# Attention and a mixture of experts on one core: TensorE's loops written out, the router's operands exchanged, the expert counts moved behind the down product

## The chip, the cores and the metric

One core of a Trainium2 chip. The metric is the time of one execution on the device in microseconds; before the change the median of three runs is 696.43 us (695.91 to 697.2). The engines are named as in the profile: PE (TensorE, with PEld its weight loads), DVE (VectorE), ACT (ScalarE), POOL (GpSimd), SP (SyncE, which here only starts transfers).

## What is computed

Input x is [4, 1024, 256]. First an attention layer on the layer-normed x, then a feed-forward layer with 8 experts, of which each row uses the best 2, beside one shared feed-forward product:

```python
x = x + attn(layernorm(x))        # pre-norm again inside, causal softmax, and its own residual
# attn(x):  x_norm = layernorm(x) * gamma + beta;  q, k, v = x_norm @ qkv
#           out = softmax(causal(q @ k.T / 16)) @ v @ o_proj + x
h = layernorm(x)
shared = silu_mul(h @ shared_gate_up_w.T) @ shared_down_w.T * sigmoid(h @ shared_gate_w.T)
probs = softmax(h @ gate_w.T)                 # 8 experts
weights, selected = top_k(probs, 2)
combined = sum over e of w_e * (silu_mul(h @ w13[e].T) @ w2[e].T)   # inner width 176
x = x + shared + combined
```

## The kernel before, in words

All five engines have programs written by hand, joined by semaphores that only count up; `wait(engine, name, n)` makes an engine wait for count n.

**First stage, 16 slots.** A slot is 256 rows; slot s = 4 b + j is part j of batch b. Three things overlap in a slot: the attention of its own rows (`qk`, `transpose_p`, `pv`, and the q and v products of the next slot), the shared feed-forward and the routing of the rows of one slot earlier (`behind`), and the down product and the scatter of the rows of two slots earlier (`behind2`). `slot` of each engine (PE L619, ACT L862, DVE L1241, POOL L1566) fixes the order by hand. Every engine writes slots 0 to 3 straight out and then runs batches 1 to 3 as a loop with a register counter, `e.Fori(1, B)` in `slots` (L245); inside the loop a wait compares with a value in a register. A final slot handles what remains.

Products are made from f32 values that are split in two halves (hi and lo), three matmuls each (`products`, L223; its matmuls have line L226). On PE in a slot from the third on: `qk(0)`, `prefix`, `down(0)` (17 matmuls), `transpose_p(0)` where j < 2, `down(1)`, `transpose_y`, `transpose_x`, `transpose_p(0)` where j >= 2, `qk(1)`, `pv(0)`, `logits`, then the six gate/up units with `transpose_p(1)`, `q_proj`, `pv(1)` and `v_proj` among them.

**Routing.** `logits` multiplies each 128 rows' transposed activations (stationary) by the router's 20 and 10 columns (moving), eight matmuls of 20 or 10 columns (L529, L531). DVE's `route_a` and the 17 steps of `route_b` find the two best experts; the last makes the mask and the running counts `cum`. `prefix` (L535) counts with two small matmuls how many rows before each row go to the same expert, into the bank `t_banks[0]` that `down(0)` writes next, so `down(0)` of a slot with j >= 2 waits for `prefix_read`, DVE's first instruction of `route_c` (L1186, tile dd). `route_c` gives the destination rows, and POOL's `scatter` (L1534) writes the activations there with four indirect transfers. On POOL a slot is `y_pow`, `y_lo`, `scatter`, `x_lo`, then `h_lo` of units 0 to 3, `x_pow`, `h_lo` of unit 4. DVE's `unit_b(u)` (L1206, tile h) waits until `h_lo(u - 2)` has run, since their f32 buffer has two places; PE's `unit(u)` waits for `unit_b(u - 2)`.

**Second stage, 72 blocks** of 128 sorted rows: `expert_gu`, `rows_T` of two blocks on, `inner_T` of the block before, `expert_down` of two before, 17 matmuls or transposes in all. PE writes 12 blocks out, runs 48 in a loop of 12 at a time and writes the last 12 out; before each piece it reads the blocks' expert numbers into registers (`experts_of`, L714, 12 values at the start and 16 at each of the five later pieces). The weights' address then comes from a register. SP, ACT, DVE and POOL have loops of their own here. Last, DVE adds the two experts' parts to the rows.

## Time and profile before

| | |
|---|---|
| median of three runs | 696.43 us (695.91 to 697.2) |
| the profiled execution, its own time | 698.47 us |
| its span, first to last instruction | 696.7 us |
| mean granted clock of PE | 0.928 of 2.4 GHz |
| PE busy | 578.3 us, 83% |
| DVE busy | 515.2 us, 74% |
| POOL, ACT busy | 315.5 us, 293.0 us |
| slots 0 to 15 | about 20 to 455 us |
| last slot and tables | 455 to 494 us |
| expert blocks on PE | 494 to 652 us |
| adding the parts | to 696.7 us |

Times inside the trace count from the span's start. In a row of a timeline the first two numbers are start and length of a run of alike instructions, `x12` is how many, and brackets at the end give the idle time before it and what ended that. "issue" means that no releaser is seen: the engine's sequencer was busy, with a jump or with register loads. A busy PE is not PE at its peak, and modelled ends of matmuls overlap the next start.

### The profile page before, as it was taken

Reading aid. Unit: us, or ns where it says so; the run is one execution under the profiler, and the core shown is the slowest. Engines: PE = TensorE matmul, PEld = TensorE weight load, DVE = VectorE, ACT = ScalarE, POOL = GpSimd, SP = SyncE. Lnnn points to the kernel's source line nnn. Section 1 sums busy time; section 2 is a strip of 40 time slices with the busy share of each in tenths; the row PEclk is TensorE's granted clock in tenths of the full one; section 3 lists DMA queues with packets and bytes.
Section 4 is the critical chain, followed back from the end, with each engine's and each line's share of the span. In section 5 each row is a group of like instructions: output and inputs, shape, how many; then the busy total and the mean of one; then the engine's idle time right before and its main releaser. Section 6 shows DMA issues by size and latency. Waiting matters only on the chain.

```text
span 696.7 us, 16195 instructions
## 1 busy us (share of the span) xinstructions
PE 578.3 (83%) x4501; PEld 547.5 (79%) x4502; DVE 515.2 (74%) x1747; ACT 293.0 (42%) x696; POOL 315.5 (45%) x444
## 2 busy tenths in 40 slices
PE   4667989899999798999888999975699999999500
PEld 3567989889899798999888999975588898898400
DVE  5558686888887678977768878765477787787566
ACT  3434444445435244454334444442245554455200
POOL 7123443445634355445345445457355555555500
PEclk9779999999999899999999999997899999999855
DMA  7421311011101021011020110213354555554298
GB/s 226 139 68 29 97 57 62 29 34 62 61 2 63 4 62 61 1 62 61 4 63 17 47 61 30 71 50 120 106 152 146 160 151 151 151 156 140 85 357 343
DMA packets 45047, 65.19 MB, mean 94 GB/s; under 512 B 6192, under 2 KB 31792, under 8 KB 44848
## 3 DMA queue, kind: packets, MB, share of 16 engines
q1 hardware_dynamic: 36144, 42.20, 20.9%
q0 software_dynamic: 6528, 17.90, 7.1%
q10 hardware_dynamic: 2304, 4.20, 1.6%
q8 instruction: 38, 0.62, 0.4%
q14 instruction: 33, 0.27, 0.2%
HBM read 35.88 MB, written 29.45 MB: 94 GB/s over the span
## 4 chain that ended last, share of the span: by engine, by line
PE 56%; DVE 17%; issue 11%; POOL 6%; DMA 5%; ACT 2%; SPq 2%; DVEq 0%; POOLq 0%; ACTq 0%
PE bank L226 22%; PE probsT L226 16%; PE scores L226 5%; DMA cx<-exp_tab 3%; PE bank L710 2%; PE scores L679 2%; POOL row_tab L1545 2%; PE bank L699 2%; PE probsT L515 2%; DVE h L1216 1%; POOL hT L1531 1%; PE bank L501 1%; PE probsT L476 1%; PE bank L490 1%; DVE x L1076 1%
## 5 line engine op out<-in xcount | busy, mean ns | idle before, releaser
L226 PE MATMUL bank<-yT,wG 128*128 128x256 f32 x1056 | 138.0, 287 | 2.3 <-DVE h L1216 2.0
L226 PEld LDWEIGHTS bank<-yT,wG 128*128 128x128 f32 x1056 | 130.5, 193 | 3.9 <-issue 2.3
L1531 POOL TENSOR_TENSOR hT<-h,hT 128x256 fp32r<-128x256 f32 x80 | 59.6, 746 | 108.4 <-ACT hT L849 108.3
L226 PE MATMUL probsT<-wE,rT 128*128 x432 | 82.8, 328 | 6.8 <-issue 6.8
L1640 POOL DMA_INDIRECT exp_tab<-eo,rows x72 | 70.9, 984 | 31.0 <-issue 26.8
L226 PE MATMUL probsT<-wS,hT 128*128 128x256 f32 x480 | 71.0, 305 | 15.0 <-DVE dd L1186 10.4
L226 PEld LDWEIGHTS probsT<-wS,hT 128*128 128x128 f32 x480 | 65.9, 210 | 16.2 <-issue 12.7
L226 PEld LDWEIGHTS probsT<-wE,rT 128*128 128x128 f32 x432 | 69.4, 191 | 8.1 <-issue 8.1
L1545 POOL DMA_INDIRECT row_tab<-y,di x64 | 67.0, 1047 | 18.3 <-issue 18.1
L226 PE MATMUL scores<-xT,qT 128*128 128x512 f32 (+2 forms) x288 | 63.7, 367 | 8.5 <-issue 8.5
L849 ACT ACTIVATE hT<-h 128x256 fp32r<-128x256 f32 x96 | 40.0, 416 | 61.8 <-DVE h L1216 61.4
L226 PEld LDWEIGHTS scores<-xT,qT 128*128 128x128 f32 x288 | 50.0, 200 | 14.9 <-issue 9.1
L226 PE MATMUL bank<-vp,pT 128*128 128x256 f32 x432 | 58.0, 286 | 1.5 <-DVE pT L1058 1.5
L226 PEld LDWEIGHTS bank<-vp,pT 128*128 128x128 f32 x432 | 54.9, 194 | 2.1 <-DVE pT L1058 1.7
L954 ACT ACTIVATE eth<-probsT 128x176 f32<-128x176 f32 x72 | 22.8, 317 | 74.7 <-PE probsT L226 74.7
L1203 DVE SCALAR_TENSOR_TENSOR th<-th,bank 128x256 f32<-128x256 f32 x96 | 40.0, 417 | 18.5 <-ACT th L838 17.5
L838 ACT ACTIVATE th<-bank 128x256 f32<-128x256 f32 x96 | 36.5, 380 | 36.9 <-PE bank L226 36.0
L944 ACT ACTIVATE rT<-scores 128x512 fp32r<-128x512 f16 x72 | 43.0, 598 | 11.3 <-PE scores L679 11.1
L1216 DVE SCALAR_TENSOR_TENSOR h<-th,bank 128x256 f32<-128x256 f32 x96 | 40.5, 422 | 7.7 <-POOL hT L1531 4.0
L226 PE MATMUL bank<-w2s,ehT 128*128 x216 | 43.4, 309 | 0.6 <-DVE ehT L1443 0.2
L1433 DVE SCALAR_TENSOR_TENSOR eth<-eth,probsT 128x176 f32<-128x176 f32 x72 | 24.3, 337 | 23.7 <-ACT eth L954 16.6
L1454 DVE TENSOR_SCALAR eo<-bank,rows 128x256 f32<-128x256 f32 x72 | 34.8, 484 | 6.0 <-DMA xs_tab<-x 3.2
(174 smaller groups left out, 1194.6 us busy)
## 6 DMA issues: line engine op xcount, KB each, us to landing
rows<-row_tab SPq DMA_DIRECT2D x72, 129.0 KB, 2.1
cx<-exp_tab SPq DMA_DIRECT2D x32, 256.0 KB, 5.1
x_in<-x SPq DMA_DIRECT2D x18, 256.0 KB, 3.2
xs_tab<-x SPq DMA_DIRECT2D x16, 256.0 KB, 2.2
acc<-xs_tab SPq DMA_DIRECT2D x16, 256.0 KB
out<-acc ACTq DMA_DIRECT2D x16, 256.0 KB, 5.2
stage<-w SPq DMA_DIRECT2D x8, 352.0 KB, 4.0
stage<-wgu SPq DMA_DIRECT2D x4, 352.0 KB, 5.9
```

Source lines behind the costliest of these rows:

```text
L226: ins = pe.matmul(dst, lhs(a), rhs(b), start=first and n == 0, stop=last and n == 2)
L838: act.activation(th[0:m, u % 2, :], g_banks[u % 2][0:m, 0:256], ACT.Tanh, scale=0.5).then_inc(sem("th_done"), 1)
L849: act.activation(hT[q0:P, 0, u, :], h32[q0:P, u % 2, :], ACT.Copy).then_inc(sem("hhi_done"), 1)
L944: act.activation(rT[:, v, :, :, :].rearrange("p h k n -> p (h k n)"), banks[v].bitcast(f16)[:, 0:512], ACT.Copy, scale=1.0 / UP).then_inc( ...
L954: act.activation(eth[:, u % 2, :], banks[2 + u % 2][:, 0:FE], ACT.Tanh, scale=0.5).then_inc(sem("eth_done"), 1)
L1203: stt(a, th[0:m, u % 2, :], 1.0, g_banks[u % 2][0:m, 0:256], ALU.add, ALU.mult).then_inc(sem("ha_done"), 1)
L1216: stt(h32[P - m:P, u % 2, :], a, 0.5, up, ALU.mult, ALU.mult).then_inc(sem("h_done"), 1)
L1433: stt(eth[:, u % 2, :], eth[:, u % 2, :], 1.0, g[:, 0:FE], ALU.add, ALU.mult).then_inc(sem("ea_done"), 1)
L1454: ts(eo[:, r % EO, :], banks[6 + r % 2][:, 0:D], rows[:, r, :].bitcast(f32)[:, D + 1:D + 2], None, ALU.mult).then_inc(sem("eo_done"), 1)
L1531: pool.tensor_tensor(hT[:, 1, u, :], h32[:, u % 2, :], hT[:, 0, u, :].bitcast(f32), ALU.subtract).then_inc(sem("hlo_done"), 1)
L1545: pool.indirect_dma_start(out=row_tab, out_offset=bass.IndirectOffsetOnAxis(ap=di[:, par, k, t:t + 1], axis=0), in_=y16[:, par, k, t, :].b ...
L1640: pool.indirect_dma_start(out=exp_tab, out_offset=bass.IndirectOffsetOnAxis(ap=rows[:, u, :].bitcast(i32)[:, D:D + 1], axis=0), in_=eo[:, ...
```

## The change

PE's two loops are gone: all 16 slots and all 72 blocks are written out, with constants in the waits. The expert numbers are read 12 at a time, inside the stream, behind `expert_gu` of the second last block of each twelve; the first twelve are read before the first `rows_T`. The router's weights become the stationary operand: two matmuls with 20 and two with 10 stationary columns and 256 moving columns give the logits transposed, ACT copies them out of the bank (`copy_lgT`), and two transposes turn them back behind `unit(0)`. The prefix goes behind `down(1)`, into bank `g_banks[1]`; `down(0)` no longer waits for `prefix_read`, and `unit(1)` now does. DVE's `route_c` moves behind the second `shared_sum` and `route_a` behind `attended(0)`; ACT's `unit_tanh(0)` goes ahead of `route_acts`; on POOL `x_lo` goes ahead of `scatter`. The other engines keep their loops. Headings name the function where line numbers are left out:

```diff
+    lgT = place("lgT", [P, 2 * P], f32)
...
+    def prefix_out(b, j):
+
+        at_end = isinstance(b, int) and b == B and j == 1
+        return (t_banks[0] if at_end else g_banks[1])[:, 0:2 * NE]
...
@@ down, transpose_p (PE)
-                if j >= 2 and t == 0:
-                    wait(pe, "prefix_read", p + 1)
...
-                    wait(pe, "prefix_read", b * SLOTS + j - 1)
@@ logits, transpose_logits, prefix, unit (PE)
+                for k in range(KD):
+                    pe.matmul(x_bank[0:20, 256:512], wR[:, k, :, :].rearrange("p h n -> p (h n)"), yT[:, 0, k, :],
+                              start=k == 0, stop=False)
+                for k in range(KD):
+                    ins = pe.matmul(x_bank[0:10, 256:512], wR[:, k, 0, :], yT[:, 1, k, :],
+                                    start=False, stop=k == KD - 1)
+                ins.then_inc(sem("lgT_done"), 1)
+
+            def transpose_logits(b, j):
+
+                wait(pe, "lgT_copied", b * SLOTS + j)
                 for t in range(2):
-                    for k in range(KD):
-                        pe.matmul(x_bank[:, t * 20:(t + 1) * 20], yT[:, 0, k, t * P:(t + 1) * P],
-                                  wR[:, k, :, :].rearrange("p h n -> p (h n)"), start=k == 0, stop=False)
-                        ins = pe.matmul(x_bank[:, t * 20:t * 20 + 10], yT[:, 1, k, t * P:(t + 1) * P],
-                                        wR[:, k, 0, :], start=False, stop=k == KD - 1)
+                    ins = pe.transpose(x_bank[:, t * P:(t + 1) * P], lgT[:, t * P:(t + 1) * P], identf[:, :])
...
+                    wait(pe, "h_done", UNITS * (p + 1))
+                dst = prefix_out(b, j)
...
+                if u == 1:
+                    wait(pe, "prefix_read", p)
@@ slot and its callers (PE)
                 if behind2:
-                    prefix(b, j)
                     down(b, j, 0)
                 if not last and j < 2:
                     transpose_p(b, j, 0)
                 if behind2:
                     down(b, j, 1)
+                    prefix(b, j)
...
                     unit(b, j, 0)
+                    transpose_logits(b, j)
                     unit(b, j, 1)
...
-            slots(pe, slot)
+            for b in range(B):
+                for j in range(SLOTS):
+                    slot(b, j)
@@ the expert blocks (PE)
...
-            rows_T(0, 0, 0)
-            rows_T(1, 1, 0)
-            steps(0, 0, RING, [None] * AHEAD + [*experts_of(0, RING)])
-            with pe.Fori(1, NBLK // RING - 1) as i:
-                steps(i * RING, i, RING, experts_of(i * RING - AHEAD, RING + AHEAD))
-            steps(NBLK - RING, NBLK // RING - 1, RING + 2, experts_of(NBLK - RING - AHEAD, RING + AHEAD))
+            experts = [*experts_of(0, RING)]
+            rows_T(0, 0, 0)
+            rows_T(1, 1, 0)
+            for n in range(NBLK + 2):
+                if n < NBLK:
+                    expert_gu(n, n % RING, experts[n])
+                if n % RING == RING - 2 and n + 2 < NBLK:
+                    experts += experts_of(n + 2, RING)
...
@@ ACT
+            def copy_lgT(b, j):
+
+                wait(act, "lgT_done", b * SLOTS + j)
+                act.activation(lgT[0:20, :], x_bank[0:20, 256:512], ACT.Copy).then_inc(sem("lgT_copied"), 1)
...
                 if behind:
+                    copy_lgT(b, j)
+                    unit_tanh(b, j, 0)
                     route_acts(b, j)
-                    unit_tanh(b, j, 0)
                     unit_tanh(b, j, 1)
@@ DVE slot
-                if behind2 and j >= 2:
-                    route_c(b, j)
                 if behind:
                     y_norm(b, j)
                 row_max(b, j, 0)
-                if behind2 and j < 2:
-                    route_c(b, j)
...
                     shared_sum(b, j, 1)
+                    route_c(b, j)
...
+                attended(b, j, 0)
                 if behind:
                     route_a(b, j)
-                attended(b, j, 0)
@@ POOL slot
+                x_lo(b, j)
                 if behind2:
                     scatter(b, j)
-                x_lo(b, j)
```

Two places show the moves. PE at the start of slot 2; probsT is the pair of banks `t_banks`, wS the shared down weights, hT the inner activations, y_61 the activations that `transpose_y` turns. Before:

```order
L455 MATMUL scores<-mask,identr 128x256
L543 MATMUL probsT<-mk,upper 128x16 [waits pTlo_done,mask_done]
L544 MATMUL probsT<-cum,ones 128x16
L226 MATMUL probsT<-wS,hT 128x256 [waits pTlo_done,prefix_read,hlast_done,hlo_done]
L226 MATMUL probsT<-wS,hT 128x256 x14
L476 MATMUL probsT<-wS,hT 128x256 x2
L226 MATMUL probsT<-wS,hT 128x256 [waits pTlo_done,hlast_done,hlo_done]
L226 MATMUL probsT<-wS,hT 128x256 x14
L476 MATMUL probsT<-wS,hT 128x256 x2
L490 MATMUL bank<-ident_72,y_61 128x128 [waits y16lo_done,h_done]
```

And the same place after the change:

```order
L227 MATMUL probsT<-wS,hT 128x256 [waits pTlo_done,hlast_done,hlo_done]
L227 MATMUL probsT<-wS,hT 128x256 x14
L480 MATMUL probsT<-wS,hT 128x256 x2
L227 MATMUL probsT<-wS,hT 128x256 [waits pTlo_done,hlast_done,hlo_done]
L227 MATMUL probsT<-wS,hT 128x256 x14
L480 MATMUL probsT<-wS,hT 128x256 x2
L555 MATMUL bank<-mk,upper 128x16 [waits h_done,mask_done]
L556 MATMUL bank<-cum,ones 128x16
L494 MATMUL bank<-ident_72,y_61 128x128 [waits y16lo_done,h_done]
```

The two small prefix matmuls stand behind both down products, and the wait for `prefix_read` is gone from the first of them.

POOL in a slot of its loop; row_tab<-y_61,di is the scatter, xT<-xg,xT is `x_lo`, hT<-h_64,hT is `h_lo`. Before:

```order
L1524 TENSOR_TENSOR y_61<-ny,y_61 128x2x256 [waits y16hi_done]
L1542 TENSOR_TENSOR idle<-half 128x2 [waits idle_done,rows_ready,dest_done]
L1545 DMA row_tab<-y_61,di 34816x258 x4
L1509 TENSOR_TENSOR xT<-xg,xT 128x2x256 [waits xhi_done]
L207 ISA
L1531 TENSOR_TENSOR hT<-h_64,hT 128x256 [waits hhi_done]
```

After:

```order
L1538 TENSOR_TENSOR y_61<-ny,y_61 128x2x256 [waits y16hi_done]
L1523 TENSOR_TENSOR xT<-xg,xT 128x2x256 [waits xhi_done]
L1556 TENSOR_TENSOR idle<-half 128x2 [waits idle_done,rows_ready,dest_done]
L1559 DMA row_tab<-y_61,di 34816x258 x4
L208 ISA
L1545 TENSOR_TENSOR hT<-h_64,hT 128x256 [waits hhi_done]
```

The scatter now starts behind `x_lo`, and so behind its wait for ACT, and stands directly ahead of the first `h_lo`.

## Rows read from the trace of the kernel before

**Rows 1.** The page: busy time, share of span, instructions of PE; the chain by engine.

```profile
PE 578.3 (83%) x4501; PEld 547.5 (79%) x4502; DVE 515.2 (74%) x1747; ACT 293.0 (42%) x696; POOL 315.5 (45%) x444
...
PE 56%; DVE 17%; issue 11%; POOL 6%; DMA 5%; ACT 2%; SPq 2%; DVEq 0%; POOLq 0%; ACTq 0%
```

**Rows 2.** Two stretches: us, busy (xcount) of PE, PEld, DVE, ACT, POOL, granted clock, DMA share, GB/s.

```profile
385.00:420.00 35.00, 33.95 (x282) 32.96 (x281) 28.58 (x108) 16.56 (x40) 15.84 (x20) 1.00 0.13 44
241.00:244.50 3.50, 3.50 (x19) 3.50 (x19) 1.76 (x8) 0.76 (x3) 1.87 (x3) 0.51 0.02 5
```

**Rows 3.** Waits of PE between 125 and 455 us: us in total, times, longest.

```profile
PE scores L226 <- issue: 8.5, 4, 2.7
...
PE probsT L226 <- DVE dd L1186: 4.2, 6, 1.1
```

**Rows 4.** PE in order of time at the first jump back of its loop.

```profile
236.78 0.50 PE L226 MATMUL scores<-xT,qT 128*128 128x256 f32 x2 [1.55 <-issue]
239.98 1.01 PE L226 MATMUL scores<-xT,qT 128*128 128x256 f32 x4 [2.70 <-issue]
...
241.12 3.50 PE L226 MATMUL probsT<-wS,hT 128*128 128x256 f32 x15
...
244.72 2.03 PE L226 MATMUL probsT<-wS,hT 128*128 128x256 f32 x15
...
249.64 0.25 PE L529 MATMUL bank<-wR,yT 128*128 128x20 f32 x1 [0.57 <-ACT xg L805]
...
250.53 3.05 PE L226 MATMUL bank<-yT,wG 128*128 128x256 f32 x24
```

**Rows 5.** DVE, then ACT in order of time at the same jump.

```profile
239.20 0.69 DVE L1041 TENSOR_TENSOR vp<-bank,vp 128x512 fp32r<-128x512 f32 x1 [2.91 <-issue]
...
241.24 0.29 DVE L1048 TENSOR_REDUCE rmax<-scores 128x1 f32<-128x128 f32 x1 [0.71 <-PE scores L455]
...
241.84 0.37 ACT L758 ACTIVATE p<-scores,nmax 128x128 f32<-128x128 f32 x1 [0.54 <-DVE nmax L1050]
```

**Rows 6.** PE in order of time where it enters its loop.

```profile
133.58 0.33 PE L515 MATMUL probsT<-identf,p 128*128 128x128 f32 x1 [2.01 <-ACT p L758]
...
139.69 0.25 PE L529 MATMUL bank<-wR,yT 128*128 128x20 f32 x1
```

**Rows 7.** PE in order of time in slots 2 and 3.

```profile
69.21 2.61 PE L226 MATMUL probsT<-wS,hT 128*128 128x256 f32 x15 [3.57 <-DVE dd L1186]
...
74.83 0.62 PE L490 MATMUL bank<-ident,y 128*128 128x128 f16 x8
...
99.95 2.62 PE L226 MATMUL probsT<-wS,hT 128*128 128x256 f32 x15 [2.60 <-DVE dd L1186]
```

**Rows 8.** DVE in order of time at the start of slot 2.

```profile
68.30 0.68 DVE L1041 TENSOR_TENSOR vp<-bank,vp 128x512 fp32r<-128x512 f32 x1
```

**Rows 9.** Groups by line: busy us, mean ns of one, idle before and its releasers.

```profile
L1545 POOL DMA_INDIRECT row_tab<-y,di x64 | 67.0, 1047 | 18.3 <-issue 18.1
...
L1524 POOL TENSOR_TENSOR y<-ny,y 128x512 f16<-128x512 f32 x16 | 18.6, 1166 | 40.8 <-ACT y L773 40.8
```

**Rows 10.** POOL in order of time in slot 4.

```profile
140.29 1.29 POOL L1509 TENSOR_TENSOR xT<-xg,xT 128x512 fp32r<-128x512 f32 x1 [0.17 <-ACT xT L816]
144.50 0.74 POOL L1531 TENSOR_TENSOR hT<-h,hT 128x256 fp32r<-128x256 f32 x1 [2.92 <-ACT hT L849]
```

**Rows 11.** DVE in slot 4: the gate product of unit 2.

```profile
146.62 0.42 DVE L1216 SCALAR_TENSOR_TENSOR h<-th,bank 128x256 f32<-128x256 f32 x1
```

**Rows 12.** Waits of PE between 455 and 665 us.

```profile
PE probsT L226 <- issue: 6.8, 6, 1.3
```

**Rows 13.** PE in order of time where it enters the loop over expert blocks.

```profile
519.83 1.12 PE L226 MATMUL probsT<-wE,rT 128*128 x6
...
521.84 1.11 PE L226 MATMUL probsT<-wE,rT 128*128 x6
...
525.11 1.23 PE L226 MATMUL probsT<-wE,rT 128*128 x6 [1.10 <-issue]
```

More of the change, by code:

```diff
@@ L538, in prefix @@
                 wait(pe, "mask_done", p + 1)
-                wait(pe, "pTlo_done", chunks_before(*((B, 0) if b == B else (b, j)), 0) if isinstance(b, int)
-                     else chunks_before(b, j, 0))
-                dst = t_banks[0][:, 0:2 * NE]
+                if isinstance(b, int) and (b, j) == (B, 1):
+                    wait(pe, "pTlo_done", chunks_before(B, 0, 0))
+                else:
+                    wait(pe, "h_done", UNITS * (p + 1))
+                dst = prefix_out(b, j)
                 pe.matmul(dst, upper[:, :], mk[:, :, :].rearrange("p t e -> p (t e)"), start=True, stop=False)
@@ L719, in experts_of @@
                 return values
-            def steps(first, m, count, experts):
-                for u in range(count):
-                    n = first + u
-                    known = isinstance(n, int)
-                    if not known or n < NBLK:
-                        expert_gu(n, u % RING, experts[u + AHEAD])
-                    if not known or n + 2 < NBLK:
-                        rows_T(n + 2, (u + 2) % RING, m + (u + 2) // RING)
-                    if not known or 0 <= n - 1 < NBLK:
-                        inner_T(n - 1, (u - 1) % RING)
-                    if known and n == 2:
-                        pe.wait_ge(sem("w_split"), NW)
-                    if not known or 0 <= n - 2 < NBLK:
-                        expert_down(n - 2, (u - 2) % RING, experts[u + AHEAD - 2])
             pe.wait_ge(sem("xs_done"), 2 * NP)
             pe.wait_ge(sem("table_done"), 1)
+            experts = [*experts_of(0, RING)]
             rows_T(0, 0, 0)
             rows_T(1, 1, 0)
-            steps(0, 0, RING, [None] * AHEAD + [*experts_of(0, RING)])
-            with pe.Fori(1, NBLK // RING - 1) as i:
-                steps(i * RING, i, RING, experts_of(i * RING - AHEAD, RING + AHEAD))
-            steps(NBLK - RING, NBLK // RING - 1, RING + 2, experts_of(NBLK - RING - AHEAD, RING + AHEAD))
+            for n in range(NBLK + 2):
[3 more added lines that the diff above has]
+                    experts += experts_of(n + 2, RING)
+                if n + 2 < NBLK:
+                    rows_T(n + 2, (n + 2) % RING, (n + 2) // RING)
+                if 0 <= n - 1 < NBLK:
+                    inner_T(n - 1, (n - 1) % RING)
+                if n == 2:
+                    pe.wait_ge(sem("w_split"), NW)
+                if n >= 2:
+                    expert_down(n - 2, (n - 2) % RING, experts[n - 2])
         @block.scalar
@@ L1127, in route_a @@
                 wait(dve, "mask_done", p)
-                parts = x_bank[:, 0:40].rearrange("p (t h n) -> p t h n", t=2, h=2)
+                parts = x_bank[:, 0:2 * P].rearrange("p (t n) -> p t n", t=2)[:, :, 0:20].rearrange(
+                    "p t (h n) -> p t h n", h=2)
                 dve.tensor_copy(lg[:, :, :], parts[:, :, 1, :]).then_inc(sem("logits_half"), 1)
@@ L1185, in route_c @@
                 wait(dve, "prefix_done", p + 1)
-                tt(dd[:, :, :], t_banks[0][:, 0:2 * NE].rearrange("p (t e) -> p t e", t=2), eoff[:, :, :], ALU.add
+                tt(dd[:, :, :], prefix_out(b, j).rearrange("p (t e) -> p t e", t=2), eoff[:, :, :], ALU.add
                    ).then_inc(sem("prefix_read"), 1)
@@ L1268, in slot @@
                 ffn_turn(s, 4, 6)
+                attended(b, j, 0)
                 if behind:
                     route_a(b, j)
-                attended(b, j, 0)
-                if behind:
                     for u in range(2):
@@ L1364, in final_slot @@
                 y_norm(B, 0)
-                route_c(B, 0)
                 v_lo(B, -1)
@@ L1369, in final_slot @@
                 shared_sum(B, 0, 1)
+                route_c(B, 0)
                 route_a(B, 0)
@@ L1393, in final_slot @@
                 shared_sum(B, 1, 1)
+            dve.memset(lgT[:, :], 0.0)
             dve.memset(half[:, :], -0.5)
```

## The prediction, made before the changed kernel had run

> **What bounds the kernel now.** I read the page first: PE is busy for 83% of the span, and the chain that ended last is PE for 56% of it [rows 1]. Then the windows: in a full stretch of 35 us PE works 33.95 us at full clock, while DVE has 28.58 [rows 2]. So in most slots PE sets the time, and what can be won lies in its few gaps. The list of its waits names them: between 125 and 455 us it stood 8.5 us for "issue" in four pieces and 4.2 us for DVE's dd in six [rows 3]. The timelines show where each gap lies and what else is late there; those are the terms below. The sum is made against the profiled execution's own 698.47 us (span 696.7), 2.04 above the median of 696.43; I subtract the same sum from the median. About 0.2% (1.4 us) is what a measurement of this kernel can tell from no change.
>
> **The jumps in the slots.** PE's loop jumps back twice. At the first jump PE has 1.55 and 2.70 us of issue idle, and the down product behind it takes 3.50 us for 15 matmuls, where the next takes 2.03 [rows 4]; the granted clock is 0.51 of 2.4 GHz there, the lower level of 1.2 [rows 2]. Written out, PE has no jump. But DVE keeps its own at the same moment: `v_lo` starts at 239.20 after 2.91 us of issue, and the row maximum then had only 0.71 us to spare for PE's late scores; ACT's exponential began at 241.84 [rows 5]. `transpose_p(0)` needs that exponential. With PE on time, scores and `down(0)` would be done near 238.2, and PE would wait until about 241.9 for the exponential. The second down product would start there instead of at 244.72 [rows 4]: 2.8 us won. Part goes back through the clock. Where PE enters the loop it stood 2.01 us for the same exponential, and from there to the router it needed 139.69 - 133.58 = 6.11 us [rows 6]; after the jump the way from the down product to the router took 249.64 - 244.72 - 0.57 = 4.35 us [rows 4]. I charge 1.8 us for that and count 1.0 for each of two jumps: **-2.0**. Bounds: 0 (clock and DVE take all) and -8.5 (all the issue time goes).
>
> The Trainium skill (Runtime: NRT & Kernel Launch, section Instruction fetch mechanics) says that a taken branch whose target is outside the loaded window stops the engine for a fetch, and prefers unrolling. The gaps of PE and DVE at the jump agree with it; by that rule alone this term would be -8.5, and DVE's rows are why I don't take it.
>
> Constants in place of registers in the waits I cost at nothing: matmuls hide the sequencer, and the first twelve expert blocks, which have constants already, follow each other as those of the loop do.
>
> **The prefix behind the down product.** In slots 2 and 3 PE stood 3.57 and 2.60 us for dd; `transpose_y` of slot 2 came at 74.83 [rows 7]. DVE was late because three weight splits stand ahead of `v_lo` at 68.30 [rows 8]. Now the down products run at once. Next late is `transpose_y`: it needs `v_lo` (ends 68.98), DVE's norm (about 0.7), ACT's copy (0.6), POOL's 1.17 [rows 9] and handovers, about 71.7, so 3.1 us earlier than now, with 1.9 us of standing left in slot 2. Slot 3 is alike, another 3.1. For a clock that may fall in the new stand I take 1.4 off: **-4.8**. Bounds -2 and -6.2. In the loop the six waits go [rows 3], since PE still has both down products to do when DVE's norm is made: **-4.2**, with 0 as the other bound. In the last slot POOL's weight splits cover a gain, so nothing there; without that cover it would be some 0.8.
>
> **The router.** Its eight small matmuls take (250.53 - 249.64) = 0.89 us; 24 matmuls of 256 columns take 3.05, 0.12 each and 0.11 without the last one's end [rows 4]. Now four of those and two transposes taken at the same 0.11 are 0.66. 0.23 us in the 11 slots that PE sets: **-2.6**. In the others DVE hides it; bounds 0 and -3.6. New is the chain of logits, ACT's copy (0.4, behind the second exponential) and the transposes, with the 12 matmuls of `unit(0)` as cover, about 1.4 us. At j = 1 `route_c` delays the second row maximum by nearly a microsecond, and the cover is just used up: **+0.6** for all batches. ACT's 16 copies cost nothing: it is 42% busy [rows 1].
>
> **POOL, where time goes back.** A scatter is four transfers of 1.05 us with 0.3 between them, 5.4 us with its first instruction [rows 9]. In slot 4 `x_lo` ran from 140.29, and the first `h_lo` then waited 2.92 us for ACT until 144.50 [rows 10]. Now the scatter begins at about 141.6 and ends at 147.0, `h_lo(0)` at 147.8. DVE's product of unit 2, which waits for it, began at 146.62 [rows 11]: 1.3 us late. At j = 0 DVE sets when the next slot starts, so this passes on; at j = 1 the same sum gives 0.25; at j = 2 and 3 there is slack of 1 to 2 us. Three batches: **+4.7**. Bounds 0 and +8.
>
> **The expert blocks.** A block starts every 2.01 us (519.83 to 521.84); the one at 525.11 comes after 3.27 us, with 1.10 of issue idle [rows 13]. PE stood 6.8 us in six such pieces [rows 12], of which I put 0.6 to the twelve loads at the start. Entry, jumps and exit cost nearly the same (the longest 1.3), so it is the 16 register loads, not the jump. Now 12 loads come five times, behind `expert_gu`, whose matmuls are queued by then. I expect 0.5 of standing in place of 1.24: **-3.7**. Bounds: -1.5 (12 loads for 16) and -6.2 (all hidden). The start's own 0.6 is swallowed by a wait for DMA. The Trainium skill (same page and section) gives about 200 ns for each register loaded; by that 12 loads take 2.4 us and this term is near 0. The gap of 1.10 us for 16 speaks against it.
>
> **Sum:** -2.0 - 4.8 - 4.2 - 2.6 + 0.6 + 4.7 - 3.7 = -12.0. So 686.5 for such a profiled execution, and **684.4** for the median.
>
> **The rivals.** A, the gaps go and nothing comes back: the clock stays up at the jumps (-5.6 for both), the loads are hidden (-6.2), the first batch gives -6.2, POOL's lateness is absorbed (0): -5.6 - 6.2 - 4.2 - 2.6 + 0.6 - 6.2 = -24.2, or 672.2. For it: PE is the busiest engine. Against it: DVE at the jump and POOL in slot 4. B, the gaps only change their names: clock and DVE take all at the jumps (0), the loads give -1.5, POOL costs 6, the rest as forecast: -6.5, or 689.9. For it: the stand of 2.01 us at the loop's entry, where no jump is to blame. C, slower: the scatter, which now also waits for the later `route_c`, starts d us after `x_lo` has ended. In the six loop slots with j = 0 and 1 the kernel loses 1.0 + d, in eight others d - 1.2. The gains without the POOL term are 16.7, so it decides at 6 + 6d + 8(d - 1.2) = 16.7, d = 1.45; at d = 3 it costs 38.4 and the time is 718. Against it: `route_c` has its input early, and its five short steps mostly end before `x_lo`. D, the long straight program stops for its code: one stop of 2.7 us per slot would give 684.4 + 43 = 728. Against it: the first batch is written out already and PE has no such issue gap in it.
>
> **How the numbers follow.** Forecast case, 679 to 687: 0.57. A, below 679: 0.16. B, 687 to 694: 0.19. C 0.03 and D 0.02, slower. No change that can be told: 0.03. The range 674 to 691 leaves out the far parts of A and B and the rest, 2 in 10. Faster by over 0.2%: 0.92; within 0.2%: 0.03; slower: 0.05.
>
> **What would show it.** In the profile of the changed kernel: no issue idle on PE at the two jumps, but 3 to 4 us for ACT's p, and DVE's 2.9 us still there; no wait for dd; in slot 2 a wait of `transpose_y` for POOL's y of about 1.9; 32 more transposes and 64 fewer small matmuls; at j = 0 POOL's first `h_lo` directly behind the scatter, and DVE's h waiting for it; five gaps of about half a microsecond in the expert blocks. Issue gaps spread over the straight stretches, or a wait for ACT's copy of the logits in every slot, would prove it wrong.

## The result, and the profile after

The changed kernel takes 683.95 us (median of 4 runs, 683.02 to 685.92) where the kernel before, on the same chip, takes 696.17 (4 runs, 695.2 to 697.2): a ratio of 0.9828, 95% interval 0.9802 to 0.9854, 12.2 us less. The forecast was 684.4, with a range of 674 to 691. Executions of one kernel differ by some us: one kernel below took from 682.8 us, with a mean granted clock of 0.942, to 691.0 us with 0.919. The profiled execution of the changed kernel took 685.92 us, 2.0 above its median, its span 684.1.

The page, the lines of [rows 1]:

```profile
PE 575.4 (84%) x4469; PEld 543.7 (79%) x4469; DVE 511.4 (75%) x1748; ACT 299.1 (44%) x712; POOL 312.0 (46%) x444
...
PE 45%; issue 18%; DVE 16%; POOL 11%; DMA 5%; ACT 3%; SPq 2%; DVEq 0%; POOLq 0%; ACTq 0%
```

PE has 32 instructions and 2.9 us of work less. The chain goes over POOL for 11% now, 6% before: the scatter lies on it.

Waits of PE between 125 and 455 us (us in total, times, longest), as [rows 3]:

```profile
PE probsT L518 <- ACT p L768: 11.2, 5, 3.6
PE probsT L227 <- issue: 6.5, 6, 1.9
PE bank L227 <- DVE h L1233: 2.0, 6, 0.4
PE probsT L518 <- issue: 1.4, 3, 0.5
```

The 8.5 us of issue ahead of scores are gone and so are the six waits for dd. In their place stand ACT's p, and an "issue" of 6.5 us which is a wait for DVE, as the views of slot 4 tell.

PE in order of time at the change of batch where its loop used to jump, as [rows 4]; then DVE and ACT there, as [rows 5]; then the window with the granted clock (the column after POOL's), as [rows 2]:

```profile
231.71 0.39 PE L480 MATMUL probsT<-wS,hT 128*128 128x256 f32 x2
235.67 0.47 PE L518 MATMUL probsT<-identf,p 128*128 128x128 f32 x1 [3.57 <-ACT p L768]
235.88 3.24 PE L227 MATMUL probsT<-wS,hT 128*128 128x256 f32 x15
```

```profile
233.18 0.69 DVE L1057 TENSOR_TENSOR vp<-bank,vp 128x512 fp32r<-128x512 f32 x1 [2.86 <-issue]
...
234.64 0.63 ACT L783 ACTIVATE y<-ny 128x512 f16<-128x512 f32 x1 [4.75 <-DVE ny L1115]
235.18 0.35 ACT L768 ACTIVATE p<-scores,nmax 128x128 f32<-128x128 f32 x1
```

```profile
235.90:239.00 3.10, 3.10 (x17) 3.10 (x17) 1.82 (x5) 0.28 (x1) 0.61 (x1) 0.56 0.00 0
```

This is the step that the prediction described. PE has no issue gap, DVE keeps its 2.86 us, ACT gets its input late, PE stands 3.57 us, and after that stand the down product takes 3.24 us at a granted clock of 0.56.

Slots 2 and 3 and the entry of the old loop, as [rows 6, 7]:

```profile
69.43 0.61 PE L494 MATMUL bank<-ident,y 128*128 128x128 f16 x8 [1.70 <-POOL y L1538]
...
71.17 1.13 PE L518 MATMUL probsT<-identf,p 128*128 128x128 f32 x5 [0.64 <-issue]
...
99.20 0.61 PE L494 MATMUL bank<-ident,y 128*128 128x128 f16 x8 [0.95 <-POOL y L1538]
...
127.87 0.33 PE L518 MATMUL probsT<-identf,p 128*128 128x128 f32 x1 [2.74 <-ACT p L768]
```

POOL in slot 4, as [rows 10]; DVE there, as [rows 11]; and PE at the start of slot 5 with the DVE instruction that it waits for:

```profile
134.70 1.32 POOL L1523 TENSOR_TENSOR xT<-xg,xT 128x512 fp32r<-128x512 f32 x1 [6.00 <-ACT xT L831]
135.97 0.20 POOL L1556 TENSOR_TENSOR idle<-half 128x2 f32<-128x2 f32 x1
...
140.21 0.96 POOL L1559 DMA_INDIRECT row_tab<-y,di  x1 [0.31 <-issue]
141.20 1.44 POOL L1545 TENSOR_TENSOR hT<-h,hT 128x256 fp32r<-128x256 f32 x2
```

```profile
141.98 0.42 DVE L1233 SCALAR_TENSOR_TENSOR h<-th,bank 128x256 f32<-128x256 f32 x1 [0.94 <-POOL hT L1545]
...
149.94 0.42 DVE L1240 TENSOR_TENSOR hT<-h,hT 64x256 fp32r<-64x256 f32 x1
```

```profile
150.46 2.01 PE L227 MATMUL probsT<-wS,hT 128*128 128x256 f32 x15 [1.94 <-issue]
```

The first h_lo runs directly behind the scatter and DVE waits 0.94 us for it. DVE then ends slot 4 late: its last hT is done at 150.36, and PE's down product, which reads it, starts 0.10 later. The 1.94 us called "issue" are this wait. All six such pieces are this wait: three of 1.94 us at j = 1 of batches 1 to 3, and three of 0.23 one slot later, where hT ends at 175.83 and PE starts at 175.93. In the kernel before the same wait took 0.4 us, three times, and the profile named DVE for it.

The expert blocks, as [rows 13], first where twelve register loads stand behind the gate product at 513.52, then the start of the stage on PE, DVE and SP:

```profile
511.50 1.11 PE L227 MATMUL probsT<-wE,rT 128*128 x6
...
513.52 1.11 PE L227 MATMUL probsT<-wE,rT 128*128 x6
...
515.64 1.16 PE L227 MATMUL probsT<-wE,rT 128*128 x6
```

```profile
500.61 0.44 PE L716 MATMUL bank<-identf,eh 128*128 128x128 f32 x2 [2.91 <-DVE eh L1450]
```

```profile
499.45 0.48 DVE L1468 TENSOR_SCALAR eo<-bank,rows 128x256 f32<-128x256 f32 x1 [4.74 <-DMA xs_tab<-x]
```

```profile
483.59 13.25 SPq L398 DMA_DIRECT2D rows<-row_tab  x12
496.88 0.43 SPq L372 DMA_DIRECT2D xs_tab<-x  x1
```

No issue gap is left; the step over the loads is 2.12 us against 2.02 ahead of it, where there were gaps of 1.10 to 1.33. At the five places the steps are 2.12, 2.09, 2.15, 2.28 and 2.34 us, 0.9 over the usual 2.01 in all; before, the five were 3.27 to 3.51, 7.0 over it. But DVE's first eo waits for the store of the last pair's x, which SP issues behind twelve loads of rows, and PE stands 2.91 us for that. The kernel before had this wait too: 3.20 us of DVE and 1.43 of PE.

**Where the time went, by landmarks.** PE's transpose_y cuts the slots. Its first one came at 42.17 us before and at 40.30 after. The kernels below whose code up to there is that of before have it between 39.96 and 40.23 or at 42.35, so I take these 1.87 us for the start's own spread and for no part of the change. From there to the last transpose_y the time fell from 417.56 to 410.88, 6.7 us; from the seventh expert block's gate product to the end of the span from 184.9 to 178.6, 6.3 us. Between, from the first rows_T to that block, it rose from 17.3 to 19.9 with the wait of 2.91 us just shown, behind which the granted clock fell to 0.66. Two kernels below with the same code up to there (loads ahead, loads twice) stood 2.32 and 1.83 us there, kept the clock at 1.00 and took 17.8 and 17.4, and three kernels with other slots took 18.9 to 19.2. So the rise is 0.1 to 2.5 us, by the execution.

### The profile page after: what moved, and what is told of

It reads as the page before. It is cut to its first block, busy times and chain, and to the rows that moved or that the text cites. A ratio compares the mean times of both kernels' runs of the same rounds, so it can differ in the third digit from the quotient of the medians.

```text
span 684.1 us, 15965 instructions
## 1 busy us (share of the span) xinstructions
PE 575.4 (84%) x4469; PEld 543.7 (79%) x4469; DVE 511.4 (75%) x1748; ACT 299.1 (44%) x712; POOL 312.0 (46%) x444
## 4 chain that ended last, share of the span: by engine, by line
PE 45%; issue 18%; DVE 16%; POOL 11%; DMA 5%; ACT 3%; SPq 2%; DVEq 0%; POOLq 0%; ACTq 0%
PE bank L227 17%; PE probsT L227 12%; PE scores L227 4%; POOL row_tab L1559 3%; DMA cx<-exp_tab 3%; PE scores L696 2%; PE bank L727 2%; POOL hT L1545 2%; PE bank L716 2%; PE probsT L518 2%; DVE h L1233 2%; POOL y L1538 2%; POOL r L1531 1%; DVE st L1015 1%; DVE ny L1115 1%
## 5 line engine op out<-in xcount | busy, mean ns | idle before, releaser
L227 PE MATMUL bank<-yT,wG 128*128 128x256 f32 x1056 | 141.2, 287 | 3.3 <-DVE h L1233 3.3
L227 PEld LDWEIGHTS bank<-yT,wG 128*128 128x128 f32 x1056 | 132.0, 193 | 6.8 <-issue 6.3
L1559 POOL DMA_INDIRECT row_tab<-y,di x64 | 63.6, 994 | 17.2 <-issue 17.1
L1523 POOL TENSOR_TENSOR xT<-xg,xT 128x512 fp32r<-128x512 f32 x17 | 22.2, 1304 | 96.5 <-ACT xT L831 96.5
L1220 DVE SCALAR_TENSOR_TENSOR th<-th,bank 128x256 f32<-128x256 f32 x96 | 39.7, 413 | 13.3 <-ACT th L853 12.7
L518 PE MATMUL probsT<-identf,p 128*128 128x128 f32 x144 | 23.2, 290 | 20.6 <-ACT p L768 18.0
```

Source lines behind the costliest of these rows:

```text
L227: ins = pe.matmul(dst, lhs(a), rhs(b), start=first and n == 0, stop=last and n == 2)
L518: ins = pe.transpose(probsT[:, kb * P:(kb + 1) * P], p32[:, kb * P:(kb + 1) * P], identf[:, :])
L1220: stt(a, th[0:m, u % 2, :], 1.0, g_banks[u % 2][0:m, 0:256], ALU.add, ALU.mult).then_inc(sem("ha_done"), 1)
L1523: pool.tensor_tensor(xT[:, 1, :, c:c + 2 * P], xg[:, :, :], xT[:, 0, :, c:c + 2 * P].bitcast(f32), ALU.subtract).then_inc(sem("xlo_done"), 1)
L1559: pool.indirect_dma_start(out=row_tab, out_offset=bass.IndirectOffsetOnAxis(ap=di[:, par, k, t:t + 1], axis=0), in_=y16[:, par, k, t, :].b ...
```

## The experiments

Each was timed beside the kernel before, which had medians of 696.5 to 697.9. By the intervals a difference to it is known to within 1.3 to 2.4 us; a difference between two of the kernels below has the uncertainty of both.

### The four parts, each alone on the kernel before

**Slots of PE written out.**

```diff
-            slots(pe, slot)
+            for b in range(B):
+                for j in range(SLOTS):
+                    slot(b, j)
```

> The kernel before with PE's sixteen slots alone written out; prefix, router and expert blocks are those of before. My theory (only half of the issue time is PE's own, DVE's jump and ACT's exponential hold the rest): 1 us less for each of the two jumps, so 694.2 against a median of 696.2; in the two places the issue gaps of PE are replaced by 3 to 4 us for ACT's p. Rival A (PE's jump was the whole of it): 5.6 to 8.5 us less, 688 to 690.5. Rival B (clock and DVE take all of it): no change within 0.2%.

Measured: 695.28 against 696.51, ratio 0.9982 (0.9964 to 1.0001), 1.2 us less. PE and then DVE at the change of batch:

```profile
239.87 0.48 PE L515 MATMUL probsT<-identf,p 128*128 128x128 f32 x1 [3.22 <-ACT p L760]
240.08 3.54 PE L226 MATMUL probsT<-wS,hT 128*128 128x256 f32 x15
...
243.85 1.08 PE L490 MATMUL bank<-ident,y 128*128 128x128 f16 x8
```

```profile
237.37 0.69 DVE L1043 TENSOR_TENSOR vp<-bank,vp 128x512 fp32r<-128x512 f32 x1 [2.89 <-issue]
```

The issue gaps became a wait for ACT's p. The two stretches from transpose_y to transpose_y over the changes of batch fell from 67.98 to 66.02 us, 2.0; the two that follow rose by 0.5 and 0.6, since PE is still at a lower clock at 243.85 (0.73 granted from 243.8 to 247, 0.90 there before): 0.9 us net for the 2.0 of the forecast. Rival A, with 5.6 us or more, is out; the interval still allows nothing at all (rival B), and it allows the 2.0.

**Expert blocks written out.** The last part of the change alone.

```diff
+            for n in range(NBLK + 2):
+                if n < NBLK:
+                    expert_gu(n, n % RING, experts[n])
+                if n % RING == RING - 2 and n + 2 < NBLK:
+                    experts += experts_of(n + 2, RING)
...
-            with pe.Fori(1, NBLK // RING - 1) as i:
```

> The kernel before with its expert blocks alone as in the change: written out, twelve register loads five times and behind expert_gu; the slots are those of before. If the loads are hidden behind queued matmuls and the blocks start every 2.01 us throughout: 6.2 us less, 690.0 against 696.2. My prediction's term (half a microsecond stays at each place): 3.7 less, 692.5. If the gap belongs to the number of loads and not to their place (12 for 16): 1.5 less, 694.7.

Measured: 690.11, ratio 0.9903 (0.988 to 0.9927), 6.4 us less. From the seventh block to the end it takes 178.3 us (184.9 before). The loads are hidden but for 0.1 to 0.2 us at each place (steps of 2.12 to 2.23).

**Prefix behind the down product**, with route_c and x_lo in their new places.

```diff
-                    prefix(b, j)
                     down(b, j, 0)
...
                     down(b, j, 1)
+                    prefix(b, j)
...
-                if behind2:
-                    scatter(b, j)
                 x_lo(b, j)
+                if behind2:
+                    scatter(b, j)
```

> The kernel before with the prefix behind the second down product in a bank of its own, DVE's route_c behind the shared sums, and POOL's x_lo ahead of the scatter; loops, router and expert blocks are those of before. My terms: -4.8 (slots 2 and 3) - 4.2 (six dd waits) + 4.7 (scatter ahead of h_lo) = -4.3, so 691.9 against 696.2. Rival A (POOL's lateness is absorbed): 9.0 less, 687.2. Rival B (clock or POOL take it): 1 us less or nothing, 695 to 696.

Measured: 693.05, ratio 0.9951 (0.9926 to 0.9976), 3.5 us less. By landmarks (stretches between one transpose_y of PE and the next, us):

```
stretch from slot     1      2      3    4+8+12  5+9+13  6+10+14   7+11     15
before              32.66  30.74  30.84   72.71   73.72    81.26   67.98  27.65
slots written out   32.52  30.71  31.02   73.88   73.84    81.26   66.02  27.67
prefix              29.40  30.00  32.21   75.07   71.61    81.02   66.46  27.10
router              32.33  30.49  30.10   72.21   73.37    80.98   68.29  27.42
the change          29.13  29.77  31.69   76.14   71.67    80.94   64.64  26.90
loads ahead         28.11  28.50  31.04   75.99   71.63    80.94   64.67  26.81
loads twice         29.43  28.52  32.36   75.84   71.63    81.01   65.04  26.82
scatter first       28.42  28.18  31.03   75.24   72.63    81.05   64.50  26.82
scatter in pieces   28.85  29.88  32.11   73.37   71.04    81.03   64.56  27.11
DVE written out     28.91  29.77  31.60   75.29   70.09    80.47   56.87  26.89
```

Rows: the kernel; columns: the slot or slots in which the stretch begins, added up; what changed at the start of slot 2 shows in the stretch from slot 1. The rows "the change", "loads ahead" and "loads twice" are of the same code in the slots (the last two kernels differ in the expert blocks only, see below), so they show how far such a number can be trusted: to 0.4 us at most in the columns from slot 4 on, but 3 us over the first three stretches together, 90.59, 87.65 and 90.31. In all three PE stood about 1.7 us for y in slot 2 and 2.74 for p ahead of slot 4. What differs is where the granted clock fell (it stands behind POOL's column), for instance in slot 2 and at the start of slot 4. First the change, then loads ahead:

```profile
70.00:80.00 10.00, 9.36 (x61) 8.49 (x61) 5.73 (x22) 5.09 (x10) 4.61 (x5) 0.83 0.19 63
120.00:131.00 11.00, 8.26 (x66) 7.92 (x65) 8.19 (x27) 3.74 (x8) 2.70 (x4) 0.93 0.01 2
```

```profile
70.00:80.00 10.00, 10.00 (x80) 9.61 (x81) 7.16 (x29) 6.18 (x16) 5.83 (x7) 1.00 0.20 68
120.00:131.00 11.00, 7.68 (x70) 7.14 (x69) 8.74 (x31) 5.65 (x12) 1.86 (x2) 1.00 0.10 29
```

In the one trace of the prefix alone slot 2 gave 3.3 us, slot 3 only 0.7, and 1.4 of that came back ahead of slot 4; with the spread just shown this trace can't price the first batch closer than about 3 us. The stretches from slots 4, 8 and 12, in which POOL is late, grew by 2.4 in all; those after them gave 2.1.

**Router stationary.**

```diff
+                    pe.matmul(x_bank[0:20, 256:512], wR[:, k, :, :].rearrange("p h n -> p (h n)"), yT[:, 0, k, :],
+                              start=k == 0, stop=False)
...
+            def transpose_logits(b, j):
+                wait(pe, "lgT_copied", b * SLOTS + j)
```

> The kernel before with the router's weights stationary, the logits copied by ACT and transposed back, ACT's tanh and DVE's attended ahead of the routing; all else is that of before. My terms: -2.6 + 0.6 = -2.0, so 694.2 against 696.2. If DVE sets the time in the slots wherever it matters: within 0.5 us of before. If the chain through ACT's copy costs more than its cover of twelve matmuls (1.4 us): slower by 0.5 to 1 us in each slot with j = 1 and more, 698 to 704.

Measured: 694.92, ratio 0.9971 (0.9954 to 0.9989), 1.6 us less. The landmarks give 0.3 to 0.7 us in each of the first slots, and from slot 4 on 1.0 in all, about 0.1 a slot; the stretches at the jumps gave nothing.

The four sum to 1.2 + 6.4 + 3.5 + 1.6 = 12.7 us; the change gives 12.2. Within their intervals, which together allow some 3 us either way, the parts add.

### What hides the register loads

**Loads ahead of the gate product**, in the changed kernel.

```diff
-                if n < NBLK:
-                    expert_gu(n, n % RING, experts[n])
                 if n % RING == RING - 2 and n + 2 < NBLK:
                     experts += experts_of(n + 2, RING)
+                if n < NBLK:
+                    expert_gu(n, n % RING, experts[n])
```

> The changed kernel with its twelve register loads ahead of expert_gu instead of behind it, where the loop of before had its sixteen; number of loads and everything else unchanged. If the place is what hides them: five issue gaps of about 0.8 us (12/16 of 1.10), so 4 us more than the changed kernel, 688 against 684. If the jump made the gaps and not the loads: no gap and no change within 0.2%.

**The same, loaded twice.**

```diff
                     experts += experts_of(n + 2, RING)
+                    again += experts_of(n + 2, RING)
...
-                    expert_down(n - 2, (n - 2) % RING, experts[n - 2])
+                    expert_down(n - 2, (n - 2) % RING, again[n - 2])
```

> The changed kernel with its register loads ahead of expert_gu and each of the five groups loaded twice, 24 in place of 12; the second set serves expert_down. With 12 loads there the step between blocks was 2.69 instead of 2.01, 0.68 us more; the kernel before had 16 loads there and at its entry 3.27, 1.26 us more. If a register load costs t on PE's sequencer and queued matmuls hide the first part, t = (1.26 - 0.68)/4 = 0.145, and 24 loads give steps of 2.01 + 0.68 + 12 x 0.145 = 4.4 us: 8.7 us more in all than with 12, about 695. If loads cost nothing of their own and a group has one fixed start: steps of 2.7 to 3.4 and at most 3.4 us more, 687 to 690. If each load costs 0.2: steps of 5.1, 12 us more, 699.

Measured: 687.02 (ratio 0.9877, 0.9847 to 0.9907) and 692.86 (0.9942, 0.9922 to 0.9962). PE at the first group with 12 loads, then with 24:

```profile
506.15 1.11 PE L227 MATMUL probsT<-wE,rT 128*128 x6
...
508.84 1.23 PE L227 MATMUL probsT<-wE,rT 128*128 x6 [0.52 <-DVE eh L1450]
```

```profile
508.83 1.11 PE L227 MATMUL probsT<-wE,rT 128*128 x6
...
512.56 1.22 PE L227 MATMUL probsT<-wE,rT 128*128 x6 [1.56 <-issue]
```

The steps are 2.69 and 3.73 us: 12 more loads cost 1.04, 0.087 each, while the first 12 cost only 0.68 over the usual 2.01. Over the five places the 60 added loads cost 4.9 us, 0.08 each. So, if all loads cost the same, a load takes about 0.09 us, and matmuls already queued cover the first four or so (an estimate: 0.68 is the price of eight); my expectations of 0.145 and of 0.2 each are both too high. At 0.09, the 16 loads of before would cost 0.68 + 4 x 0.087 = 1.03 by themselves, against 1.26 read at the loop's entry, 1.37 to 1.50 at its three jumps and 1.44 at its exit: what the jump adds to the entry is only some 0.2 us there. Behind the gate product the same 12 loads cost 0.1 to 0.3: place matters more than number. The first step of 2.69 is 0.57 above the changed kernel's 2.12, the five together 2.5 us, and the medians differ by 3; the name "DVE eh" for these gaps is the profile's, though the twelve loads alone were moved.

### What came back

**Scatter ahead of x_lo again**, in the changed kernel.

```diff
-                x_lo(b, j)
                 if behind2:
                     scatter(b, j)
+                x_lo(b, j)
```

> The changed kernel with POOL's scatter ahead of x_lo again. In slot 4 of the changed kernel the destinations are written by 132.75 and x_lo waits for ACT until 134.70, so POOL stands; with the scatter first it runs from 132.9 to 138.2, x_lo to 139.5, still ahead of PE's q_proj at 141.3, and the first h_lo ends at 140.3 instead of 141.9. My theory now: DVE's wait of 0.94 us for POOL at j = 0 goes, 1 to 3 us less than the changed kernel (681 to 683 against 684). Rival (x_lo 3.3 us later holds PE's q_proj or the chain into the next slot): 1 us or more per slot, 690 to 700. Third: nothing that can be told.

Measured: 683.92, ratio 0.9821 (0.9788 to 0.9855): no difference to the changed kernel that can be told. The stretches from slots 4, 8 and 12 took 75.24 us instead of 76.14, those after them 72.63 instead of 71.67. My theory got its gain where it looked and lost it one slot later. From slot 4 on the two kernels took 320.2 and 320.3 us. That POOL does x_lo first is worth nothing that shows. (The first three stretches, 3 us shorter here, are so in "loads ahead" too, and say nothing of the scatter.)

**Scatter in pieces.**

```diff
                 if behind2:
-                    scatter(b, j)
+                    scatter(b, j, (0, 1))
                 if behind:
                     for u in range(UNITS - 2):
                         h_lo(b, j, u)
+                        if behind2 and u < 2:
+                            scatter(b, j, (2 + u,))
```

> The changed kernel with POOL's scatter in pieces behind x_lo: two transfers, h_lo(0), one transfer, h_lo(1), one transfer, h_lo(2), h_lo(3). The first h_lo ends at 139.4 instead of 141.9 in slot 4, so DVE's 0.94 us for POOL at j = 0 is gone. If POOL's lateness costs 1.3 us at j = 0 and 0.25 at j = 1 as my prediction had it: 4.7 us less at most, and by the 0.94 read in the changed kernel's trace about 3 (681 against 684). If it is absorbed later in the slot: nothing that can be told.

Measured: 681.75, ratio 0.9791 (0.9763 to 0.9818), 2.2 us less than the change by the medians; the two intervals overlap, so the landmarks have to decide. POOL in slot 4:

```profile
137.87 0.96 POOL L1559 DMA_INDIRECT row_tab<-y,di  x1 [0.30 <-issue]
139.10 0.74 POOL L1545 TENSOR_TENSOR hT<-h,hT 128x256 fp32r<-128x256 f32 x1 [0.27 <-ACT hT L864]
140.00 0.98 POOL L1559 DMA_INDIRECT row_tab<-y,di  x1 [0.16 <-issue]
```

The first h_lo ends at 139.84 instead of about 141.9. The stretches from slots 4, 8 and 12 fall from 76.14 to 73.37, 0.9 each, and those after them by 0.2 each, where three traces of the same code differ by 0.3 us in the sum of three stretches at most: POOL's lateness at j = 0 was real.

**DVE's slots written out**, in the changed kernel.

```diff
-            slots(dve, slot)
+            for b in range(B):
+                for j in range(SLOTS):
+                    slot(b, j)
```

> The changed kernel with DVE's sixteen slots written out as well; ACT, POOL and SP keep their loops. DVE stood 2.86 us for issue at its jump (v_lo at 233.18), and PE then 3.57 and 3.52 us for ACT's p. If DVE's jump makes that wait: v_lo and the row maximum about 2 us earlier, PE's wait down to 1.0 to 1.5 us, 3 to 5 us less in all for the two jumps (679 to 681 against 684). If ACT's own jump is next late: 0 to 1.5 us less. If DVE's longer straight code stops for instructions elsewhere: more time than the changed kernel.

Measured: 673.89, ratio 0.9667 (0.9641 to 0.9693), 10 us less than the change, two to three times what I had expected (3 to 5). DVE and PE at the change of batch, and PE's clock in the down product:

```profile
229.20 0.69 DVE L1057 TENSOR_TENSOR vp<-bank,vp 128x512 fp32r<-128x512 f32 x1
```

```profile
232.00 0.33 PE L518 MATMUL probsT<-identf,p 128*128 128x128 f32 x1 [0.91 <-ACT p L768]
232.21 2.02 PE L227 MATMUL probsT<-wS,hT 128*128 128x256 f32 x15
```

```profile
232.20:234.10 1.90, 1.90 (x17) 1.90 (x17) 1.39 (x5) 0.28 (x1) 0.64 (x1) 1.00 0.00 0
```

DVE does not stop, PE waits 0.91 instead of 3.57, and the product takes 2.02 instead of 3.24, at full clock. That is 3.9 us, and the two stretches over the changes of batch give 64.64 - 56.87 = 7.8. So DVE's jumps held back what the change had taken from PE's. From the kernel before these two stretches fell by 67.98 - 56.87 = 11.1 us, more than the 8.5 of issue; the down product behind each jump, 3.50 us before and 2.02 now, is most of the rest. DVE's slots written out with PE's loop kept was not run, so how the 11.1 divide between the two engines depends on the order in which they are changed. The other 3 us or so lie in the slots between; the stretches from slots 5, 9 and 13 are 0.5 us shorter each. Why is open: constants in place of registers in DVE's waits, which came with the same edit, are one candidate, not tested by itself.

**All engines' slots written out**, in the changed kernel (the same edit on SP, ACT, DVE and POOL).

> The changed kernel with the sixteen slots of all engines written out: SP, ACT, DVE and POOL as well as PE. With DVE's alone written out it took 673.9; its trace has PE waiting 12.8 us for ACT's p in nine pieces against 18.0 in eight. If ACT and POOL had their jumps inside waits that they have anyway (ACT works 44% of the span, POOL 46%): 673 to 674.5, no difference from DVE's alone. If ACT's jump now sets the wait for p at the two places: 1 to 3 us less, 671 to 673. If five long programs stop for instructions: above 675.

Measured: 672.95, ratio 0.9669 (0.9642 to 0.9696): no difference from DVE's alone that can be told.

### A faster kernel

DVE written out, the scatter in pieces, and on SP the last store of x among the loads of rows:

```diff
             for u in range(RING):
                 load_rows(u, u, 0)
-            store_xs(B, 1)
+                if u == 3:
+                    store_xs(B, 1)
```

> The changed kernel with DVE's slots written out, POOL's scatter in pieces among its h_lo, and on SP the store of the last pair's x (xs_tab) behind the fourth load of rows instead of behind the twelfth, where DVE's first eo waited 4.7 us for it and PE 2.9 us for eh. If the three gains add: 673.9 - 2.2 (scatter) - 2 to 3.5 (store) = 668 to 670. If DVE, written out, has taken up what the scatter delayed: 670 to 672. If DVE's wait only moves to the next load: 671.5 to 673.

Measured: 667.45 us (665.29 to 668.84), ratio 0.9576 (0.955 to 0.9601), 29.1 us less than the kernel before and 16.5 less than the change, about the sum of the three gains (668 to 670 had been expected of it). SP and DVE at the start of the expert blocks:

```profile
469.99 3.71 SPq L398 DMA_DIRECT2D rows<-row_tab  x4
473.75 0.43 SPq L372 DMA_DIRECT2D xs_tab<-x  x1
```

```profile
481.44 0.48 DVE L1471 TENSOR_SCALAR eo<-bank,rows 128x256 f32<-128x256 f32 x1
```

DVE's first eo waits for nothing. From the first rows_T to the seventh block it is 15.05 us, against 19.06 with DVE written out alone: 4.0 us by the store in these two traces. The kernels with the store behind twelve loads spread from 17.2 to 19.9 there, and the next one, with the store moved too, took 15.7, so 1.5 to 4.8 us is what can be said.

With the other engines written out as well:

> As the version with DVE's slots, the scatter and the store of the last x changed (667.5 against 696.6 of the kernel before), with the slots of SP, ACT and POOL written out as well. If the other engines' jumps lie inside waits that they have anyway: no difference that can be told, 666.5 to 668.5. If ACT's jump is what PE waits for at the two places in which the batch changes: 1 to 2 us less, 665.5 to 666.5. If the longer programs stop for instructions: above 669.

Measured: 668.07, ratio 0.9582 (0.9557 to 0.9607): no difference that can be told.

## Why the prediction was right

The sum was -12.0 and the measured change -12.2, but errors of opposite sign stand in that agreement, and its closeness is luck. The expert blocks gave more than forecast, and the other three parts less by their medians. Only the error of the expert blocks is outside its interval (5.1 to 8.4 us less, for 3.7); the forecasts of the other three lie inside theirs.

- **Jumps, -2.0:** alone -1.2 by the medians. The mechanism is as told (3.22 and 3.57 us of waiting for p, a granted clock of 0.56 behind it, DVE's 2.86 of issue), and the run with DVE written out shows the 7.8 us that it withheld. By landmarks 2.0 us came and 1.1 went back through the clock. Near the mark, since that return was charged.
- **Prefix and POOL, -4.8 - 4.2 + 4.7 = -4.3:** alone -3.5 (-1.7 to -5.2). "Slot 3 is alike, another 3.1" was too much in every trace: the stands there fell by 1.0 us (a wait of 0.95 for y and 0.64 of issue ahead of transpose_p in place of 2.60), and the stretch by 0.7 to 1.0 with the prefix alone and in the change, by 2.2 in the two other traces of the change's slots. Behind it PE stood 2.74 for p at the loop's entry where it had stood 2.01 [rows 6]. DVE sets that point: v_lo starts at 125.38, directly behind two weight splits of 1.69 us together, and the row maximum for that p at 126.62, while PE's scores had ended at 123.1 (trace of the change). So PE's earlier arrival buys nothing there; this last slot of the batch had been costed at no loss without naming who sets it. Over the first batch 94.24 us became 91.61 with the prefix alone, -2.6 for my -4.8, but with a spread of 3 us between traces of one code that isn't shown to be wrong. From slot 4 on the sum had -4.2 + 4.7 = +0.5, and the trace of the prefix alone has -2.1: there the loss was overestimated. POOL's lateness was forecast at 1.3 for each j = 0 and 0.25 for each j = 1, 4.7 in all; the scatter in pieces returned 0.9 and 0.2, by landmarks 3.2 us from slot 4 on and by the medians 2.2.
  What the first wait in slot 2 would be was read well: 1.70 for POOL's y, where 1.9 stood in the forecast.
- **Router, -2.6 + 0.6 = -2.0:** alone -1.6, by landmarks from slot 4 on -1.0. The copy of the logits never became a standing wait of a slot: in the trace of the router alone PE stood 0.3 us for it, once.
- **Expert blocks, -3.7:** alone -6.4. This is the term that was mis-sized. I had taken 0.5 of standing at each of five places, from the thought that loads behind queued matmuls are covered in part. They cost 0.1 to 0.3, 0.9 in all. The bound of -6.2 was near the truth.
- **The start of the expert stage**, which I had not costed, took back 2.5 us in the profiled execution of the change, and 0.1 to 0.5 in the two other traces with the same code up to there: PE waits for a store that SP's queue orders behind twelve loads, 2.91, 2.32 and 1.83 us where it had been 1.43.

On the loads, the Trainium skill (Runtime: NRT & Kernel Launch, section Instruction fetch mechanics) gives about 200 ns per register, for a load that the same page describes as one from HBM. The loads here read a table in SBUF, and the two runs give 87 ns for them, so the figure doesn't carry over. I had read [rows 13] as speaking against it by dividing the gap, which leaves out what the queued matmuls cover; the conclusion held, the reason did not. The same section's rule on taken branches accounts for more than I allowed: of the 8.5 us that this term would be by the rule alone, some 7.8 appeared only once both engines on the path were written out. That the engines stop for a fetch no trace here shows, and PE's jump over expert blocks added only some 0.2.

The rivals: A's 672.2 was its own list of what would happen if nothing came back; loads hidden was right in it, the clock at the jumps was not, and its 6.2 for the first batch was reached in one of the three traces of the change's slots (6.6, router included) and missed in the other two (3.7 and 3.9). B was right in one of its parts, the prefix's small net gain. C and D are out: the change is faster, the scatter starts directly behind x_lo (135.97 behind 134.70 + 1.32), and five engines written out run no slower than two.

## What to carry to other kernels

A loop's jump can cost on each engine that has one, and here the engines jump at about the same time. Writing out only the busiest one turned its issue gap into a wait for the next engine's: 1.2 us of some 9 came that way and the rest with the second engine. Writing out the other three gained nothing that can be told. After such a change read who the new wait names, and follow it to an issue gap elsewhere.

Register loads cost little behind matmuls that are already queued (0.1 to 0.3 us for twelve) and most of their time in front of a product (0.5 to 0.8): move them before counting them.

When a busy engine gets earlier, look at single-queue orders that were set for the old times: one store behind twelve loads cost some 2 to 5 us, a scatter in one piece ahead of small steps 2 to 3.

Before a few us are read out of one trace, look at a second trace of the same code. Here three of them agree to 0.4 us in each column from slot 4 on and differ by 3 us in the first batch, where the granted clock fell in one and not in another.

## What the runs showed of the hardware

- A register load on PE: 0.087 us (24 against 12 loads between the same two products: 3.73 and 2.69 us), about four of them covered by queued matmuls (an estimate from the 0.68 us of the first twelve).
- DVE's jump back over a batch of four slots: 2.81 to 2.91 us of issue (before, slots written out, the change). PE's jump in the slots: 1.55 + 2.70 [rows 4], in the expert blocks some 0.2.
- PE, standing 3.57 us and starting again, worked at a granted clock of 0.56 for the next 3.1 us; standing 0.91 us, at 1.00.
- The same stand did not always bring the same clock: behind 1.70 us in slot 2 the granted clock from 70 to 80 us was 0.83 in the change, and 1.00 behind 1.71 us in "loads ahead", with the same code.
- A wait called "issue" of 1.94 us on PE was a wait for DVE, which ended 0.10 us ahead of it: a name in the list of waits is to be checked on the timeline.
